# Norm factors of two batches inside attention's last step, and a new order of maxima and reads in a quantised stage

### What is the reference?

```python
x = layernorm(x + attn(x))                # latent attention, 16 heads, causal
x = layernorm(x + quant_experts(x))       # batch b has weights of its own, b = 0..3
x = layernorm(x + golden_ffn(x))          # 8 gated experts, weighted by a router

def smooth_quant_linear(x, w):            # quant_experts: gate/up, silu(gate) * up, down
    s = sqrt(max|x| per column / max|w| per column)
    xs, ws = x / s, w * s
    x_q, w_q = (round(a / (max|a| per row / 127)) for a in (xs, ws))
    return x_q @ w_q.T * x_scale * w_scale.T
```

### What was edited?

The norm's buffers are placed before attention ends, and its factors are computed in three calls: batches 0 and 1 in attention's last step on VectorE, batches 2 and 3 between the maxima of inputs and those of weights, batch 0 again at the stage's end as before. ScalarE applies the first ones behind attention's last mix, and those of batches 2 and 3 behind the first linear's silu. The maxima go through inputs first. ScalarE reads batch 0's turned inputs before it rounds batch 1's.

```diff
@@ attention_phase, ScalarE, behind the loop over pairs
             mix(NS * NP - 1, 1)
+            act.wait_ge(g.factors_ready, 1)
+            for b in range(PAIR):
+                norm_rows(nc, g.norm, g.shift, lambda t: g.res[:, t, :], range(b * QB, b * QB + QB)).then_inc(g.normed_act, 1)
@@ attention_phase, VectorE
+            def first_factors():
+                count = PAIR * QB
+                part = norm_part(g.norm, 0, count)
+                norm_factors(nc, g.links, part, count)
+                norm_shift(nc, g.shift[:, 0:count], part).then_inc(g.factors_ready, 1)
...
                         mix(j - 1, 0)
+                        if s == 7 and last:
+                            first_factors()
@@ new helpers
+def norm_part(space, first, n):
+    return tuple(x[:, first:first + n] for x in space[:-1]) + (space[-1],)
+def norm_shift(nc, shift, space):
+    return nc.vector.scalar_tensor_tensor(shift, space[1][:, :, 0], -1.0, space[2][:], ALU.mult, ALU.mult)
+def norm_rows(nc, space, shift, rows, tiles):
+    for t in tiles:
+        last = nc.scalar.activation(rows(t), rows(t), ACT.Identity, bias=shift[:, t:t + 1], scale=space[2][:, t:t + 1])
     return last
@@ first_quant_phase
-        TOPS = ((0, 1), (0, 0), (1, 1), (1, 0))
+        TOPS = ((0, 0), (1, 0), (0, 1), (1, 1))
@@ ScalarE
-            for b in range(B):
-                normalise(1, range(b * QB, b * QB + QB))
...
-                round_x(0)
-                round_x(1)
-                read_turns(0, 0)
-                read_turns(1, 0)
+                for u in both:
+                    round_x(u)
+                    read_turns(u, 0)
                 read_turns(0, 1)
                 read_turns(1, 1)
...
+                if i == 0:
+                    act.wait_ge(factors_ready, 2)
+                    norm_rows(nc, norm, shift, lambda t: g.res[:, t, :], range(PAIR * QB, NT)).then_inc(normed_act, 1)
@@ VectorE
-            norm_factors(nc, start, norm, NT)
-            nc.vector.scalar_tensor_tensor(shift[:], norm[1][:, :, 0], -1.0, norm[2][:], ALU.mult,
-                                           ALU.mult).then_inc(factors_ready, 1)
...
                     for at, (u, side) in enumerate(TOPS):
+                        if at == 2:
+                            part = norm_part(norm, PAIR * QB, NT - PAIR * QB)
+                            norm_factors(nc, start, part, NT - PAIR * QB)
+                            norm_shift(nc, shift[:, PAIR * QB:], part).then_inc(factors_ready, 1)
                         for k in range(KD):
```

More of the change, by code:

```diff
@@ L433, in turned_at, with kept @@
             return bank[:, at:at + S - k * P]
+        def kept(name, shape, words):
+            g.kept_at += 4 * words
+            return m.at(name, shape, F32, g.kept_at - 4 * words)
+        g.kept_at = nc.sbuf_base
+        g.norm = (g.stats, kept("norm_mean_var", [P, NT, 2], 2 * NT), kept("norm_inv", [P, NT], NT),
+                  kept("norm_variance", [P, NT], NT), kept("norm_t", [P, NT], NT), kept("norm_carry", [P, 2], 8))
+        g.shift = kept("norm_shift", [P, NT], NT)
         fold_in, rope_in = g.fold_in, g.rope_in
@@ L808, in add @@
                         dve.wait_ge(out_added, QB * n + t + 1)
-                        nc.vector.bn_stats(g.stats[:, b * QB + t, :], g.res[:, b * QB + t, :])
+                        last = nc.vector.bn_stats(g.stats[:, b * QB + t, :], g.res[:, b * QB + t, :])
+                    if b == PAIR - 1 and tiles[-1] == QB - 1:
+                        g.links.link(last)
+            def first_factors():
[3 more added lines that the diff above has]
+                norm_shift(nc, g.shift[:, 0:count], part).then_inc(g.factors_ready, 1)
+            g.links = Chain(dve, g.quant_step)
             def pair(p, first, last):
@@ L921, in norm_apply @@
     return last
+def norm_part(space, first, n):
[5 more added lines that the diff above has]
+        last = nc.scalar.activation(rows(t), rows(t), ACT.Identity, bias=shift[:, t:t + 1], scale=space[2][:, t:t + 1])
+    return last
 def norm_space(m, name, n, stats=None):
@@ L950, in first_quant_phase @@
         per = m.sb("per", [P, U, 2, KD])
-        norm = norm_space(m, "norm", NT, g.stats)
-        shift = m.sb("norm_shift", [P, NT])
+        norm, shift = g.norm, g.shift
         round_bias = m.sb("round_bias", [P, 2])
@@ L967, in first_quant_phase @@
         factor_ready = m.sem("factor_ready")
-        factors_ready, normed_act = m.sem("norm_factors_ready"), m.sem("normed_act")
-        dve_step = m.sem("quant_dve_step")
+        factors_ready, normed_act = g.factors_ready, g.normed_act
         block = stack.enter_context(nc.Block())
@@ L1052, in _ @@
                         nc.scalar.activation(gated[:, u], hidden[:, u, :, 0:INNER], ACT.Silu).then_inc(silu_done[u], 1)
-            normalise(2, range(QB // 2, QB))
+                if i == 0:
+                    act.wait_ge(factors_ready, 2)
+                    norm_rows(nc, norm, shift, lambda t: g.res[:, t, :], range(PAIR * QB, NT)).then_inc(normed_act, 1)
+            act.wait_ge(factors_ready, 3)
+            norm_rows(nc, norm, shift, lambda t: g.res[:, t, :], range(QB // 2, QB)).then_inc(normed_act, 1)
         @block.vector
         def _(dve):
-            start = Chain(dve, dve_step)
+            start = g.links
             nc.vector.memset(round_bias[:, 0:1], ROUND)
             start.link(nc.vector.memset(round_bias[:, 1:2], -ROUND))
-            def normalise(n_first, n):
-                norm_factors(nc, start, norm, n)
-                nc.vector.scalar_tensor_tensor(shift[:], norm[1][:, :, 0], -1.0, norm[2][:], ALU.mult,
-                                               ALU.mult).then_inc(factors_ready, 1)
-                return norm_apply(nc, norm, lambda t: g.res[:, t, :], range(n_first))
             chain = start
@@ L1166, in _ @@
             norm_stats(nc, start, norm, lambda t: g.res[:, t, :], QB)
-            norm_factors(nc, start, norm, QB)
-            nc.vector.scalar_tensor_tensor(shift[:], norm[1][:, :, 0], -1.0, norm[2][:], ALU.mult,
-                                           ALU.mult).then_inc(factors_ready, 1)
+            part = norm_part(norm, 0, QB)
+            norm_factors(nc, start, part, QB)
+            norm_shift(nc, shift[:, 0:QB], part).then_inc(factors_ready, 1)
             norm_apply(nc, norm, lambda t: g.res[:, t, :], range(QB // 2))
@@ L2406, in build @@
             stats = m.sb("res_stats", [P, NT, 6])
+            factors_ready, normed_act = m.sem("norm_factors_ready"), m.sem("normed_act")
+            quant_step = m.sem("quant_dve_step")
         with ExitStack() as inner:
```

### What does the profiler show before the change?

One profiled execution on the slowest core, in us unless ns is written; L12 is line 12 of the kernel. 1 busy time (PEld: TensorE's weight loads), 2 busy tenths in 40 slices (PEclk: granted clock), 3 DMA queues, 4 the chain that ended last, 5 costly groups with the idle time before them and its releaser, 6 DMA issues.

```text
span 2116.5 us, 27622 instructions
## 1 busy us (share of the span) xinstructions
PE 2006.2 (95%) x9824; PEld 1654.5 (78%) x9824; DVE 1336.7 (63%) x2831; ACT 803.5 (38%) x1748; POOL 672.8 (32%) x550
## 2 busy tenths in 40 slices
PE   7699999999999999976799999999999999999997
PEld 6578888888888888865578787788877788888886
DVE  6567777777777777779773344634357755554456
ACT  4444444444444444435333232222323333333432
POOL 1211111112222111102422333033204566667772
PEclk9899999999999999996899999999999999999999
DMA  4100000000000000030202221021112011111101
GB/s 171 53 27 11 16 15 12 14 12 14 12 14 12 14 12 1 1 120 1 90 1 80 80 70 47 24 80 60 29 62 80 1 60 40 60 60 60 60 21 40
DMA packets 63959, 86.58 MB, mean 41 GB/s; under 512 B 16128, under 2 KB 28288, under 8 KB 63872
## 3 DMA queue, kind: packets, MB, share of 16 engines
q1 hardware_dynamic: 50560, 82.27, 11.4%
q10 hardware_dynamic: 13312, 3.15, 0.8%
HBM read 78.07 MB, written 4.19 MB: 39 GB/s over the span
## 4 chain that ended last, share of the span: by engine, by line
PE 43%; DVE 6%; ACT 1%; issue 1%; ACTq 0%; DMA 0%; DVEq 0%
PE ring_bank L91 12%; PE ring_bank L92 12%; PE ring_bank L93 12%; PE side_bank L93 2%; PE side_bank L91 2%; PE side_bank L92 2%; DVE ring_bank L2145 1%; DVE h_lo L2147 1%; ACT h_hi L1837 1%; DVE late_amax L1969 1%; PE side_bank L1523 0%; ACTq L1789 0%; DVE res L919 0%; DMA late_quantised_t<-late_quantised_rows 0%; PE side_bank L1575 0%
## 5 line engine op out<-in xcount | busy, mean ns | idle before, releaser
L867 POOL TENSOR_TENSOR qrot_swapped<-qrot_swapped,sin 128x512 f32<-128x512 f32 x32 | 41.4, 1294 | 590.2 <-DVE qrot_swapped L757 590.2
L91 PE MATMUL ring_bank<-hi_down,h_hi 128*128 128x512 f32 x512 | 203.4, 397 | 11.4 <-DVE h_lo L2147 11.4
L2181 DVE SCALAR_TENSOR_TENSOR res<-ring_bank,weight,res 128x512 f32<-128x512 f32 x128 | 92.4, 748 | 187.8 <-PE ring_bank L93 187.8
L93 PE MATMUL ring_bank<-hi_down,h_lo 128*128 128x512 f32 x512 | 201.4, 393 | 0.0
L686 ACT ACTIVATE probs<-score_bank,neg_max 128x512 f32<-128x512 f32 (+3 forms) x256 | 132.5, 525 | 176.2 <-DVE neg_max L774 176.2
L2310 POOL TENSOR_TENSOR lo_gate<-raw_gate,hi_gate 128x512 fp32r<-128x512 f32 x36 | 46.9, 1303 | 393.5 <-ACT hi_gate L1750 391.4
L91 PE MATMUL ring_bank<-xt_hi,hi_gate 128*128 128x512 f32 x372 | 150.5, 405 | 1.4 <-DVE xt_lo L2065 1.4
L2145 DVE TENSOR_TENSOR ring_bank<-ring_bank,silu 128x512 f32<-128x512 f32 x72 | 50.1, 696 | 158.0 <-ACT silu L1835 157.9
L92 PE MATMUL ring_bank<-xt_lo,hi_gate 128*128 128x512 f32 x372 | 146.6, 394 | 0.0
L93 PE MATMUL ring_bank<-xt_hi,lo_gate 128*128 128x512 f32 x372 | 146.5, 394 | 0.0
L1835 ACT ACTIVATE silu<-ring_bank 128x512 f32<-128x512 f32 x72 | 43.0, 598 | 243.4 <-PE ring_bank L93 225.5
(11 more groups left out here) (452 smaller groups left out, 5773.3 us busy)
## 6 DMA issues: line engine op xcount, KB each, us to landing
raw_gate<-in_w_g SPq DMA_DIRECT2D x16, 1024.0 KB, 5.3
raw_up<-in_w_u SPq DMA_DIRECT2D x16, 1024.0 KB, 7.9
raw_down<-in_w_d SPq DMA_DIRECT2D x16, 1024.0 KB, 5.2
res<-in_x SPq DMA_DIRECT2D x4, 1024.0 KB, 8.4
raw_o<-in_w_o_t SPq DMA_DIRECT2D x8, 512.0 KB, 3.9
out_y<-res SPq DMA_DIRECT2D x8, 512.0 KB, 2.9
x_t<-in_x_t SPq DMA_DIRECT2D x3, 1024.0 KB, 6.0
raw_q<-in_wq_nope SPq DMA_DIRECT2D x8, 384.0 KB, 3.2
```

Of the source, the lines that this page charges most:

```text
L91: nc.tensor.matmul(out, w_hi, x_hi, start=start, stop=False)
L93: return nc.tensor.matmul(out, w_lo, x_hi, start=False, stop=stop)
L867: nc.gpsimd.tensor_tensor(rot_swapped[:], rot_swapped[:], g.sin[:], ALU.mult).then_inc(rope_swapped, 1)
L2181: nc.vector.scalar_tensor_tensor(row, down[t][:], weight[:, u * QB + t, e:e + 1], row, ALU.mult, ALU.add).then_inc(down_added, 1)
```

### What were the times without the change?

| | us |
|---|---|
| three runs | 2117.38 (median), 2111.43, 2118.83 |
| profiled execution | 2118.38 |
| its span | 2116.5 |
| TensorE busy | 2006.2 (95%) |
| VectorE busy | 1336.7 (63%) |
| ScalarE busy | 803.5 (38%) |

### What happened to the run time?

The kernel needs nearly the same time, 0.26% more.

The changed kernel takes 2119.59 us (median of 12 runs, 2116.07 to 2123.74), the kernel before 2114.69 us in the same comparison (12 runs, 2111.43 to 2118.83). The ratio is 1.0026, 95% interval 1.0018 to 1.0034: about a quarter of a per cent slower, 4.9 us by the medians. The forecast counted from 2117.38 us, the median of the first three of the runs before, so its difference is to be compared as well as its total. The profiled execution of the changed kernel took 2120.43 us, its span is 2118.5 us.

The account below looks back on a forecast made before the run. The prediction took VectorE as nearly always busy in the changed stretch, so its waits count. Terms +3.0 (attention's end), -2.5 (maxima), +2 and +2 (two linears) sum to +4.5 us: 2122 us, range 2113 to 2129.

Parts of the forecast that it names:

- +3.0 for attention's end: In attention's tail, eight tiles' factors (3.4 us) stand before the last head's pt_lo, so attention ends about 3.0 us later.
- -2.5 for the maxima: At the quantised stage's start, maxima begin some 5.5 us earlier, less 3.4 us of factors between them: net about -2.5 us.
- +2 for each linear: In both linears, four reads before batch 1's rounding put the last read, and the last clamp, about 2 us later each.
- within half a per cent: Whole kernel: a hair slower at 2122 us, no change by half a per cent; chance of same 0.83.
- the forecast's 2.4 us: On ScalarE, batch 1's rounding starts some 2.4 us late, behind four reads at 0.92 us a bank; TensorE waits for it.
- The rival of a lower clock in these turns: In both linears' turns, new idle stretches drop TensorE from 2.4 to 1.2 GHz; part of the 2130 us case, slower 0.13.
- its strongest way to a slower kernel: Idle stretches drop TensorE to 1.2 GHz in mix, projection and both linears' turns: 2130 us; chance of slower 0.13.
- its own parts, 5.5 us less 3.4: Maxima: some 5.5 us earlier start without waiting for DMA, against 3.4 us for the other eight tiles' factors between them.
- the batches 2 and 3 normalisations cost nothing: On ScalarE, the eight normalisations of batches 2 and 3 fall into a gap and cost nothing.

### Why was the prediction right?

The measured 2119.59 us, +4.9 us by the medians, lies within the forecast of 2122 us (2113 to 2129) with +4.5 us as the sum (+3.0 for attention's end, -2.5 for the maxima, +2 for each linear); "within half a per cent" was the likeliest case and is what came. That the sum is so close is in part luck: by the trace attention's end cost 2.1 us more than its term, the maxima gave 1.1 us more and the two linears cost 0.5 us more, and these misses partly cancel.

**The main cause is the new order of ScalarE's rounding and reading.** The forecast said that reading batch 0's four turned banks first would start batch 1's rounding 2.4 us late and so put the last clamp some 2 us later in each of the two linears. With this reorder alone, all else as before, the kernel took 2120.43 us, ratio 1.0026 (1.0014 to 1.0038). With the reorder alone taken back, the changed kernel took 2117.16 us, ratio 1.0007 (0.9998 to 1.0016). By the trace, counted from each linear's scaling, the wide linear's last clamp came 2.1 us later and the narrow linear's 2.3 us later (its first eviction 2.9 us); a part of that, 0.3 to 0.5 us, was made up between the linears. The size was right. The mechanism was too: ScalarE had idled 2.0 us before that rounding, and the reads were to fill this gap, but the turns they read did not exist yet: the first came 1.21 us after ScalarE was free, the others made reads 0.85 us apart, since TensorE turned at its low clock. From there to the rounding are 1.21 + 3.14 = 4.35 us, against a gap of 2.00, so it started 2.3 us late; the forecast's 2.4 us stood without a working (3.68 us of reads less the gap are 1.7). Over the whole sequence ScalarE waited 3.3 us for TensorE in place of 2.0 us for VectorE, and TensorE in turn stood 3.59 us for batch 1's rounded rows, which it had waited 1.25 us for. The rival of a lower clock in these turns brought little: in the wide linear sixteen of them took 3.68 us before and 3.58 us in the changed kernel, and in the narrow one the sixteen turns of weights behind them took 3.62 us instead of 3.07, the clock being low for longer.

**The factors in attention's tail were priced too low.** The forecast let them delay the end of attention by 3.0 us: 3.4 us of factors less a gap of 0.35 us. They took 3.18 us and delayed pt_lo, the operand the last mix waits for, by 2.75 us, as argued. But attention ended 5.1 us later. The other 2.4 us is TensorE's clock. It fell from 2.4 to 1.2 GHz (granted clock 0.50) behind an idle stretch of 3.59 us, by chance as long as the one in the linear, and most of the mix and the first third of the projection ran at the low level (0.63 us a product instead of 0.39): from the mix's first product to the first of the last adds it is 7.50 us instead of 5.27, for the same products and the same pause of 1.41 us. The forecast had this as its strongest way to a slower kernel and not as a term of the sum; it came true for the tail. With the factors moved behind the last mix the idle stretch was 0.85 us, the clock stayed up, the tail cost 1.6 us, and the kernel took 2118.07 us, 1.5 us less than the changed one.

**The maxima gave more than forecast.** The sum had -2.5 us (its own parts, 5.5 us less 3.4, give -2.1); it was -3.6 us. The maxima start 0.7 us into the stage instead of 6.7, 6.0 us earlier and not 5.5, and the second factors cost 3.18 us between them and not 3.4. The term left out is the pace of the turns: TensorE came from the projection at the full clock, so VectorE's 0.6 us per maximum set the pace, where before the first four maxima came 0.85 us apart behind turns at the low clock; that is 0.8 us. No run had the new order of the maxima alone; the 3.6 us are read from the trace.

**What cancelled.** Tail and maxima together cost 5.1 - 3.6 = 1.5 us, 0.07% of the time, and the kernel with ScalarE's old order, which keeps these two, took 1.5 us more by its ratio (interval 0.9998 to 1.0016, so not told from zero). Taking both losses out, old order and factors behind the mix, gave 2113.13 us, ratio 0.9996 (0.9987 to 1.0005): no gain that can be told. The work that was moved had been free where it stood, under the 5.6 us in which the stage waits for its weights, so there was little to win. That the batches 2 and 3 normalisations cost nothing held: ScalarE still waited 3.65 us after them.

**What stays open.** The next stage's first 30 us, from its start to VectorE's third product with a `silu`, differed between the profiled executions by up to 3 us. They took 30.7 and 30.9 us in the two kernels with the factors where they had been, and 27.8 to 29.5 us in the four with the factors moved. The clock has a part in it: it was low for 5.7 us behind a wait of 2.9 us in the kernel before, and for 3.2 us at the start of the stage's products in the changed one. One execution of each kernel, with no experiment aimed at it, does not tell whether the change gains something there, so it is not put down to the change.

### What carries over to other kernels?

Filling an engine's wait with work from later in its queue helps only if that work's inputs are there when the wait begins; otherwise the engine swaps one wait for another and delays whoever needs what it did next. Here the gap belonged to a chain of three engines, and moving reads ahead of a rounding moved that rounding, and with it TensorE's next turns. Before work is put into a gap in front of a matrix phase, count its whole length against the idle time that TensorE will then have: the delay can cost about twice itself, through the clock (here 5.1 us for 2.75). And work that was hidden under a load must land in another gap of its size to gain anything.

### What did the runs show of the hardware?

The clock fell after the idle stretch, not in it. In the changed kernel TensorE's first three products behind 3.59 us of idle time still came 0.23 to 0.31 us apart (granted clock 1.00), the clock was low from about 922.3 us, 0.8 us into the mix, and full again from 929.2 us. With ScalarE's old order in it, this tail has the same instructions and the same idle time (3.60 us), and the low clock lasted from 921.3 to 931.3 us, 10 us instead of 7, for 1.55 us of tail time. So the price of the same idle stretch differed by 1.55 us between two executions.

At the low level 512-column products came 0.43 us apart, at the full one 0.23 to 0.24. The Trainium skill, page "TensorE: Matmul & The Clock Gate", section "Wait — 56ns, not 53.3ns?", gives 426.7 ns and 215.7 ns at the two levels for back-to-back products of this width. The low figure agrees with the trace; the full one is some 0.02 us lower than here.

A chain of thirteen small dependent VectorE operations took nearly the same time at each width seen here: 0.20 to 0.21 us from one start to the next, for 16, 8 or 4 columns. Splitting the sixteen tiles' factors in two therefore cost 2 x 3.18 us instead of 3.88 us.
